# Gated attention: scores from dense keys in 64-row tiles, four-pair units, and block decays from relayed bf16 cumulated gates

**Profile.** One profiled execution on the slowest core, in us unless ns is written; L12 is line 12 of the kernel. 1 busy time (PEld: TensorE's weight loads), 2 busy tenths in 40 slices (PEclk: granted clock), 3 DMA queues, 4 the chain that ended last, 5 costly groups with the idle time before them and its releaser, 6 DMA issues. The chain is left out here.

```text
span 1320.5 us, 25209 instructions
## 1 busy us (share of the span) xinstructions
PE 903.3 (68%) x8236; PEld 630.0 (48%) x8236; DVE 793.5 (60%) x1615; ACT 551.3 (42%) x1205; POOL 577.6 (44%) x659
## 2 busy tenths in 40 slices
PE   0678878878787884209991959984577774506993
PEld 0345545545454462008871328833456554205882
DVE  5366776667676777202226129999999999600223
ACT  1456756567475661005441631015555551203441
POOL 3347466373645741353451000006777790072442
PEclk9989998899999996659995979997897888757997
DMA  2312304032140404027752690000001011015675
GB/s 70 127 46 85 127 5 129 2 129 70 62 129 2 129 3 194 24 73 183 201 153 79 197 216 1 1 0 0 0 0 64 0 32 33 3 52 150 195 203 165
DMA packets 129403, 110.08 MB, mean 83 GB/s; under 512 B 21984, under 2 KB 115104, under 8 KB 128928
## 3 DMA queue, kind: packets, MB, share of 16 engines
q1 hardware_dynamic: 123760, 98.08, 25.5%
q0 software_dynamic: 5120, 10.53, 2.3%
q10 hardware_dynamic: 432, 0.20, 0.1%
HBM read 64.01 MB, written 44.65 MB: 82 GB/s over the span
## 5 line engine op out<-in xcount | busy, mean ns | idle before, releaser
L583 DVE TENSOR_SCALAR a_mag<-a_pS 128x1024 int32<-128x1024 int32 (+1 forms) x192 | 182.1, 955 | 129.6 <-PE a_pS L767 128.6
L271 POOL TENSOR_TENSOR a_pw<-a_pw,a_decay 128x128 f32<-128x128 f32 (+1 forms) x192 | 121.4, 635 | 184.8 <-ACT a_pw L375 183.9
L375 ACT ACTIVATE a_pw<-a_mag,a_eps_a 128x1024 f32<-128x1024 f32 (+1 forms) x192 | 173.7, 928 | 65.1 <-DVE a_mag L583 64.8
L1053 POOL DMA_INDIRECT ys_dram<-f_yo,f_who x96 | 91.9, 957 | 129.0 <-DVE f_yo L1253 110.4
L1241 DVE TENSOR_SCALAR f_ysT<-f_bY,f_b2s 128x256 f32<-128x256 f32 x48 | 23.2, 484 | 176.0 <-PE f_bY L1341 174.6
L795 PE MATMUL a_pOff<-a_pw,a_vo 128*18 128x64 f32 x3584 | 125.3, 224 | 0.0
L1600 POOL TENSOR_TENSOR d_pb_p<-d_Q,d_s_sb 128x512 f32<-128x512 f32 x32 | 37.3, 1166 | 196.1 <-ACT d_s_sb L1700 196.1
L767 PE MATMUL a_pS<-a_qf,a_kf 128*128 128x128 bf16 (+7 forms) x512 | 98.2, 295 | 10.6 <-issue 7.1
L795 PEld LDWEIGHTS a_pOff<-a_pw,a_vo 128*18 128x18 f32 x3584 | 103.9, 101 | 0.0
L2073 PE MATMUL d_c<-d_pb_p,d_ident 128*128 128x256 f32 x256 | 72.1, 451 | 46.3 <-POOL d_pb_p L1606 46.3
L1045 POOL DMA_INDIRECT xs_dram<-f_xa,f_pos x64 | 61.7, 964 | 93.6 <-DVE f_pos L1226 74.7
(11 more groups left out here) (333 smaller groups left out, 1897.6 us busy)
## 6 DMA issues: line engine op xcount, KB each, us to landing
parts_scratch<-a_parts SPq DMA_DIRECT2D x32, 384.0 KB, 3.9
f_w1s<-in_L_ffn_w_dram SPq DMA_DIRECT2D x48, 256.0 KB
f_w2s<-in_L_ffn_w_dram SPq DMA_DIRECT2D x48, 256.0 KB
a_kc<-parts_scratch SPq DMA_DIRECT2D x8, 1024.0 KB, 6.6
a_qf<-parts_scratch SPq DMA_DIRECT2D x8, 1024.0 KB, 9.2
xs_dram<-blank SPq DMA_DIRECT2D x12, 516.0 KB, 5.2
f_xs<-xs_dram SPq DMA_DIRECT2D x48, 129.0 KB, 2.3
parts_scratch<-a_parts SPq DMA_DIRECT2D x16, 256.0 KB, 4.3
```

The source lines that it names most:

```text
L271: pool.tensor_tensor(own, own, decay[:, k, m, pairs_of(hf, qs), :], ALU.mult)\
L375: act.activation(pw[:, n % 4, 0:N], mag[:, n % 3, 0:N], ACT.Square, bias=eps_a[:, 0:1])\
L583: dve.tensor_scalar(mag[:, n % 3, 0:2 * N].bitcast(I32).rearrange("p (l t) -> p l t", l=2), pS[:, 2 * (n % 2):2 * (n % 2) + 2, 0:N].bitcas ...
L1053: pool.indirect_dma_start(ys_dram[f][:, :], bass.IndirectOffsetOnAxis(ap=who[:, q, a:a + 1], axis=0), yo[:, q, a, :], None).then_inc(ys_ou ...
```

**Timings so far.**

| | before |
|---|---|
| time, median of 3 runs | 1319.91 us (1317.05 to 1323.99) |
| the profiled execution, its time | 1322.38 us |
| its span | 1320.5 us |
| PE, DVE, ACT, POOL busy, whole span | 903.3, 793.5, 551.3, 577.6 us |
| PE busy in 290 to 350 us (60 us of attention) | 48.57 us |
| DVE, ACT, POOL busy in the same 60 us | 41.74, 37.29, 37.15 us |
| PE busy in 230 to 290 and 350 to 410 us | 49.34 and 47.39 us |
| granted TensorE clock in 290 to 350 us | 1.00 |

**Reference program.**

```python
x = x + attention(layernorm(x), W)          # the layer that is changed
x = x + ffn(layernorm(x), ...)
x = x + delta_rule(layernorm(x), ...)
x = x + ffn(layernorm(x), ...)

def attention(x, W):                        # 16 heads of 8 channels
    q, k, v, gates = split(x @ W.T)
    log_G = cumsum(log_sigmoid(gates), axis=1)
    S = Q @ K.T                             # per head, 512 x 512
    Z = 2 * log(abs(S) + 1e-7) + log(1 / sqrt(8)) + log_G[t] - log_G[s]
    P = exp(where(t >= s, Z, -inf) - rowmax)
    return (P @ V) / sum(P)
```

**Change tried.**

- Scores: the keys stay dense (`kf` as it comes from memory). For each pair two matmuls of 64 rows and 64 columns, one per head, replace one of 128 by 128. VectorE's `expand` and the zeroed `kf` go.
- Units: always four pairs, one key block, and a range of at most four query blocks; still 24 a batch. Only a unit whose range begins at its own key block has a diagonal multiply (16 of 24).
- Decay inside a block: the cumulated log gates are made by one more float32 matmul, split into three bf16 parts, sent through memory by DMA into two layouts, and one bf16 matmul of 30 rows gives the difference of "here" and "there". GpSimd's `ramps` go. The mask matmul stays.
- `with Fori(...)` over batches becomes a Python loop in all engines; one activation table set is loaded ahead; `values` on ScalarE is split in two; the places between the units at which the steps of the next batch and the finishing steps are issued are moved.

```diff
+KC = 6 + 3 * NP
-        kc = sb("kc", [P, NP, T], BF16)
-        kf = sb("kf", [P, 2, NP, NM, 2, L], BF16)
+        kf = sb("kf", [P, 2, NP, T], BF16)
+        here = sb("here", [KC, NM, P], BF16)
+        there = sb("there", [KC, NP, NM, L], BF16)
+        BLOCKS = [part for m in range(NM) for part in
+                  ([(m, m, m + 4 - m // 2), (m, m + 4 - m // 2, NM)] if m < NM // 2 else [(m, m, NM)])]
         def unit(n):
             hf, r = divmod(n, HU)
-            if r < NM:
-                return hf, r // 2, (2 * (r % 2), 2 * (r % 2) + 1)
-            return hf, r - NM // 2, (0, 1, 2, 3)
+            return (hf,) + BLOCKS[r]
-        TURN, QK, VALUES, SUMS, DECAY, EXPAND = 4, 6, 10, 15, 16, 18
-        FIN = (1, 3)
+        TURN, QK, VALUES, SUMS, DECAY = 7, 9, 12, 16, 22
+        FIN = (3, 5)
+        def decay_pair(n):
+            i = (n - DECAY) % NU
+            return (2 * i, 2 * i + 1) if i < NM // 2 else ()
...
+            def cumulated(bb):
+                sp.wait_ge(s["cum_split"], 4 * bb + 5)
+                sp.dma_start(cums[0].rearrange("q a m c -> (a m) q c"), cum3[:, :, :]).then_inc(s["cum_out"], 16)
+                sp.dma_start(cums[1].rearrange("q a m c -> q (a m c)").rearrange("q (x a m t) -> (a m) q x t", x=2, a=NP, m=NM),
+                             cum3[:, :, :].rearrange("p q (x t) -> p q x t", x=2)).then_inc(s["cum_out"], 16)
+                sp.wait_ge(s["cum_out"], 32 * bb + 32)
+                sp.wait_ge(s["decay_ps"], NM * bb)
+                sp.dma_start(here[6:KC, :, :], cums[0].rearrange("q a m c -> (q a) m c")).then_inc(s["cum_in"], 16)
+                sp.dma_start(there[0:6, :, :, :].rearrange("r a m t -> r (a m t)"),
+                             cums[1].rearrange("q a m c -> q (a m c)").rearrange("q (x f) -> (q x) f", x=2))\
+                    .then_inc(s["cum_in"], 16)
+                sp.wait_ge(s["cum_in"], 32 * bb + 32)
...
-            with sp.Fori(1, B - 2, 2) as b:
+            for b in range(1, B - 2, 2):
...
-            def ramps(bb, m, first=False):
-                pool.tensor_tensor(ramp[:, m % 2, :, :],
-                                   tri[:, :].unsqueeze(1).broadcast_to([P, NP, L]),
-                                   logg[:, 0:64].rearrange("p (a m) -> p a m", m=NM)[:, :, m:m + 1]
-                                   .broadcast_to([P, NP, L]), ALU.mult).then_inc(s["ramp_done"], 1)
             def batch(b, k, last=False):
                 for n in range(NU):
-                    diagonal(b, n, k)
+                    if on_diagonal(n):
+                        diagonal(b, n, k)
-                    if DECAY - 2 <= n < DECAY - 2 + NM:
-                        ramps(b + 1, n - DECAY + 2)
...
+            act.preload_act_table_set("natural_log_exp_and_others")
+            def cum_high(bb):
+                act.activation(cum3[:, 0, :], M0[0:64, 192:320], ACT.Copy).then_inc(s["cum_split"], 1)
+            def cum_mid(bb):
+                act.activation(cum3[:, 1, :], cum_r[:, :], ACT.Copy).then_inc(s["cum_split"], 1)
...
+            def cum_rest(bb):
+                dve.tensor_tensor(cum_r[:, :], M0[0:64, 192:320], cum3[:, 0, :], ALU.subtract)\
+            def cum_low(bb):
+                dve.tensor_tensor(cum3[:, 2, :], cum_r[:, :], cum3[:, 1, :], ALU.subtract)\
-            def expand(bb, k, par, first=False):
-                dve.tensor_copy(kf[lo:hi, k, :, :, par, :].rearrange("p a m t -> p (a m) t"),
-                                kc[lo:hi, :, :].rearrange("p a (m t) -> p (a m) t", t=L))\
...
+                pe.matmul(M0[0:64, 192:320], logg[:, 0:64], upto[:, :], start=True, stop=True)
...
             def decay_sums(bb, m):
-                pe.wait_ge(s["ramp_done"], NM * bb + m + 1)
+                pe.wait_ge(s["cum_in"], 32 * bb + 32)
-                pe.matmul(M[:, :], after[:, :], ramp[:, m % 2, :, :].rearrange("p a t -> p (a t)"),
+                pe.matmul(M[:, :].rearrange("p (a t) -> p a t", t=L), here[:, m, :], there[:, :, m, :],
                           start=True, stop=False)
             def scores(b, k, n):
-                for l, Q in enumerate(qs):
+                for Q in range(4):
                     p = 2 * Q + hf
-                    half = len(qs) // 2
-                    at = width(m) * (l % half)
-                    ins = pe.matmul(pS[:, 2 * (n % 2) + l // half, at:at + width(m)], kf[:, k, p, m, :, :].rearrange("p x t -> p (x t)"),
-                                    qf[:, k, p, L * m:T], start=True, stop=True)
+                    at = L * (end - first) * (Q % 2)
+                    for par in range(2):
+                        lo, hi = L * par, L * par + L
+                        ins = pe.matmul(pS[lo:hi, 2 * (n % 2) + Q // 2, at:at + L * (end - first)],
+                                        kf[lo:hi, k, p, L * m:L * m + L], qf[lo:hi, k, p, L * first:L * end],
+                                        start=True, stop=True)
             def attend(b, k, n):
-                pe.wait_ge(s["pdg_done"], NU * b + n + 1)
+                if first == m:
+                    pe.wait_ge(s["pdg_done"], ND * b + diagonals(n))
+                else:
+                    pe.wait_ge(s["sq_done"], NU * b + n + 1 + AHEAD_MAG)
```

More of the change, by code:

```diff
@@ L60, in sem @@
             return ctx.enter_context(nc.semaphore(name))
+        cums = [nc.dram_tensor(f"cum_scratch{i}", [3, NP, NM, P], BF16, kind="Internal").ap() for i in range(2)]
         scratch = nc.dram_tensor("parts_scratch", [2, 2, P, NPARTS, T], BF16, kind="Internal").ap()
@@ L176, in features @@
                     .then_inc(s["feat_q"], 16)
+            def cumulated(bb):
[10 more added lines that the diff above has]
+                sp.wait_ge(s["cum_in"], 32 * bb + 32)
             features(0, 0)
+            cumulated(0)
             def batch(b, k, last=False):
@@ L184, in batch @@
                     features(b + 1, 1 - k)
+                    cumulated(b + 1)
             batch(0, 0)
-            with sp.Fori(1, B - 2, 2) as b:
+            for b in range(1, B - 2, 2):
                 batch(b, 1)
@@ L201, in step @@
                 pool.wait_ge(s["c_step"], st)
-            for t, val in ((ident, 0.0), (ident_b, 0.0), (upto, 0.0), (after, 0.0), (same, 0.0), (tri, 1.0),
-                           (never, 0.0), (zeros, 0.0)):
+            for t, val in ((ident, 0.0), (ident_b, 0.0), (upto, 0.0), (same, 0.0), (never, 0.0), (zeros, 0.0)):
                 step(pool.memset(t[:, :], val))
@@ L212, in _ @@
             for h in range(2):
-                for t in (upto, after, same):
+                for t in (upto, same):
                     step(pool.memset(t[L * h:L * h + L, L * h:L * h + L], 1.0))
@@ L228, in _ @@
             pool.memset(guard[:, 3:4], 0.0).then_inc(s["consts"], 1)
+            step(pool.memset(here[:, :, :], 0.0))
+            step(pool.memset(there[:, :, :, :], 0.0))
+            for q in range(3):
+                step(pool.affine_select(out=here[:, :, :].rearrange("p m (x t) -> p m x t", x=2),
+                                        in_=here[:, :, :].rearrange("p m (x t) -> p m x t", x=2),
+                                        compare_op=ALU.not_equal, fill=1.0, base=-2 * q,
+                                        pattern=[[0, NM], [-1, 2], [0, L]], channel_multiplier=1))
+                step(pool.affine_select(out=there[:, :, :, :].rearrange("p a m t -> p a (m t)"),
+                                        in_=there[:, :, :, :].rearrange("p a m t -> p a (m t)"),
+                                        compare_op=ALU.not_equal, fill=-1.0, base=-6 - NP * q,
+                                        pattern=[[-1, NP], [0, NM * L]], channel_multiplier=1))
+            pool.wait_ge(s["c_step"], st)
+            pool.sem_inc(s["cum_split"], 1)
             pool.wait_ge(s["guard_step"], 2)
@@ L269, in diagonal @@
                 pool.wait_ge(s["decay_sb"], NM * b + m + 1)
-                own = pw[:, sl, 0:len(qs) * width(m)].rearrange("p (l t) -> p l t", l=len(qs))[:, :, 0:L]
-                pool.tensor_tensor(own, own, decay[:, k, m, pairs_of(hf, qs), :], ALU.mult)\
+                own = pw[:, sl, 0:4 * L * (hi - lo)].rearrange("p (l t) -> p l t", l=4)[:, :, 0:L]
+                pool.tensor_tensor(own, own, decay[:, k, m, hf:NP:2, :], ALU.mult)\
                     .then_inc(s["pdg_done"], 1)
-            for m in range(NM):
-                ramps(0, m, first=True)
             for j in range(NM - 1):
@@ L289, in _ @@
             batch(0, 0)
-            with pool.Fori(1, B - 2, 2) as b:
+            for b in range(1, B - 2, 2):
                 batch(b, 1)
@@ L321, in split_mid, with values @@
                 act.activation(parts[:, t, 1, :], rest[:, t, :], ACT.Copy).then_inc(s["split_mid"], 1)
-            def values(bb, k, first=False):
+            def values(bb, k, q, first=False):
                 act.wait_ge(s["gate_sb"], 4 * bb + 3)
@@ L331, in values @@
                     act.wait_ge(s["vo_done"], 7 * (bb - 1))
```

(106 more changed lines are left out.)

53 lines of the change are left out of this document (24 added, 29 removed).

**After the run.** The kernel now needs 1.4% more time.

| | before | after |
|---|---|---|
| time, median of 10 runs | 1320.18 us | 1338.27 us (1330.59 to 1347.16) |
| ratio after to before | | 1.0144 (1.0116 to 1.0172) |
| the profiled execution | 1322.38 us | 1343.09 us |
| its span | 1320.5 us | 1341.2 us |
| last residual add of attention | 501.8 us | 519.2 us |

A forecast was written before the change was run, and what follows sets the result against it. TensorE was taken as the nearest thing to a bound in attention; savings of 6 + 4 less costs of 1.5 + 0.5 gave 8 us a batch, 64 us in eight, so 1320 - 64 = 1256 us. Predicted 1254 us, range 1215 to 1290.

The forecast's parts named there:

- busy share of 48.6 of 60 us: Attention stage: TensorE, the nearest thing to a bound, taken as some 46 us of matmul and 10 us of gaps a batch.
- sum of the steady batches: Attention batches: 6 + 4 - 1.5 - 0.5 = 8 us saved a batch, 64 us in eight.
- Cheaper decays: Decays on TensorE: eight bf16 matmuls, about 3 us, replace 9.0 us of float32 matmuls, saving 6 us a batch.
- Shorter waits: TensorE's waits for the diagonal multiply, finishing sums and loop branch: 6.8 us a batch, of which 4 counted as saved.
- Scores in 64-row tiles: Scores on TensorE: 192 matmuls a batch for 64, tile pairs side by side, 1.5 us more for extra weight loads.
- The relay of the gates through memory: Two short DMA trips before the decays, with about six units (12 us) to hide in: 0.5 us more a batch.
- The first batch: Start of attention: it cannot hide the relay but loses ramps and expansion too, so no net change.
- The strongest way to a slower kernel: Attention: serial tiles add about 8 us a batch and the relay lands some 4 us late, 1330 us; slower given 0.07.

The follow-up runs named there:

- the stale relay: The changed kernel with constants built after the maximum over partitions and decays of batches 1 to 7 using the previous batch's relayed gates: 1292.20 us, ratio 0.9773.

**Why the prediction was wrong.**

The forecast was 1254 us (its sum gave 1256, 64 us faster); measured were 1338.27 us, 18 us slower. **The main cause is TensorE's clock: in every batch TensorE now stops for 1.9 us for GpSimd and for 3.7 us for the relayed gates, and from these stops on it runs at half clock, for 24 us in most batches. Keeping it busy through them gave back 40 us.** With 26 useless matmuls a batch put into those stops, and nothing arriving sooner, the kernel fell from 1.0059 to 0.9756 of the time before (from 1329.5 to 1289.5 us, with the constants moved in both). With the relay's wait taken away instead (decays from the previous batch's gates) it fell to 0.9773, and with that and the stop for GpSimd filled to 0.9546.

The runs put a size on 78 of the 82 us between the sum's 1256 us and the measured 1338 us: 11 us for the start (0.85 points of the time before, by moving the constants), 40 us for the clock (3.03 points, by filling the stops), and 27 us for the wait for the relay itself (2.10 points between the filled stops with and without that wait, 1289.48 and 1262.01 us). The last part is 3.8 us a batch (51.3 to 47.5), and the wait measured 3.7 us.

- **The forecast took TensorE's durations at the clock of the kernel before: this is the step that failed.** It read the busy share of 48.6 of 60 us as a bound from which work could be subtracted. The clock in the steady stage was 0.92 and 1.00 before, 0.74 after. TensorE's busy time fell only to 46.2 of 60 us, since what stayed became slower: the untouched mask matmul went from 379 to 606 ns in 250 to 310 us. This is shown by the two kinds of run that raised the clock; what exactly makes it fall is open, since some stops of the same length did not bring it down (last section). With the clock held at 1.00 a batch took 51.3 us, with the relay's wait gone as well and the clock at 0.91 it took 47.5; the forecast's batch was 56.3 - 8 = 48.3. So the sum of the steady batches comes out about right if TensorE stays at speed and does not wait for the relay.
- **Cheaper decays, bf16 in place of float32 matmuls, 6 us a batch: right at full clock.** Both decay matmuls together took 75.0 + 25.0 = 100.0 us before and 37.3 + 37.5 = 74.8 us after, 3.2 us a batch saved. With the clock held they took 54.0 us, 5.8 us a batch.
- **Shorter waits, 4 us a batch: mostly eaten by new ones.** In 230 us of steady batches (170 to 400 us) the wait for the finishing sums fell from 8.8 to 1.3 us, the loop's two stops of 3.6 us went, and the diagonal multiply kept 10.0 of 12.0 us. But the new places of the steps brought waits that the forecast had not looked for: 8.7 us before the gate sums (which the profile puts down to no releaser) and 5.0 us before the values (0.9 us in the kernel before).
- **Scores in 64-row tiles, 1.5 us more a batch: measured 2.7 (98.2 to 119.5 us in eight batches), and 0.7 with the clock held (104.1 us).** That the two tiles of a pair run side by side was right: in the kernel before, dense tiles and straight code alone gave 0.9838, with 101.6 us for the scores.
- **The relay of the gates through memory, "mostly hidden, 0.5 us": this term was mis-sized too; the relay was late by 3.7 us a batch** ((39.4 - 13.3)/7, all waits less the first batch's). The forecast gave it six units or 12 us; the split is only ready at 288.3 us and the decays are wanted at 293.2, 5 us later, and the relay took 8.8 us, 5.9 of them until its writes had landed. They were issued while 2 MB of features were being loaded at 348 GB/s (287 to 290 us). That this load delays them is read from the trace, and other batches point the same way: where the writes were issued 0.6 us behind the last load's issue (at 64.0 us), the reads of the relay could go after 8.3 us, and where they were issued 5.4 us behind it (at 404.5 us), after 4.2 us. Putting the relay ahead of the features was not tried.
- **The first batch, "nothing": the start came 11 us later.** Building the constant rows on GpSimd came ahead of a maximum over partitions on which VectorE waits in order. Moved behind it, the kernel gained 0.85%. The full diff has these eight instructions at that place (its shortened print leaves them out), but the forecast priced only the steps that repeat. Batch 0 also waits 13.3 us for its own relay and takes 2.9 us more than before (47.9 against 45.0).
- **The strongest way to a slower kernel was named half right**: 1330 us by serial tiles and a relay late by 4 us. The relay was late by just that; the tiles were not serial; the clock took their place. That the time came near 1330 us is luck.

The changed kernel ends its attention 17.4 us later in the trace, and the rest of the span is 3.3 us longer. Behind attention all traces of this study took between 817.6 and 823.3 us; the two lowest are changed kernels, so this part does not follow the change, and its spread is not explained. With GpSimd's ramps and the float32 matmuls put back into the changed kernel, two decays at a time, the time was that of before (0.9991), with 41.5 us of waiting for ramps; it does not say how much of the loss belongs to the relay.

The Trainium skill, "TensorE: Matmul & The Clock Gate", section "HAM oscillation — how this bites in real kernels", describes a kernel whose wait for data before every block lets the clock fall, so that "Every single K-tile" starts slow. The trace agrees: the clock was 0.50 from 293 to 314 us, and for 14 to 24 us in each of the batches between 170 and 380 us. The cure that the Trainium skill names there is to keep the work contiguous; here work without use kept the clock at 1.00.

**What to carry to other kernels.**

Before subtracting work from TensorE, look at what the work did for the clock: where the removal, or a new wait, opens a stop, price the stretch behind it at half speed, or fill the stop. A small transfer can be slow where large ones are on the DMA engines ahead of it (here 5.9 us until two writes of 48 KB had landed), so count its time from the moment its data are ready to the moment they are wanted, in the trace, not in units of the schedule. Constants built once on GpSimd cost the first batch what it waits for, and even behind that wait they can slow VectorE (0.28 to 2.69 us here).

**What the hardware showed that was not expected.**

- With the relay's wait gone, a stop of TensorE of 1.93 us, with 0.81 us of work in the 3 us around it, was followed by half clock for about 10 us, though TensorE was busy 3.00 of 3 us from 269 us on. In the changed kernel the half clock lasted from 291 to 315 us.
- The length of a stop does not settle it. The stop before the gate sums was 2.2 us in three kernels: in the changed one (until 281.2 us) and in the one with the stale relay and a filled stop (until 240.7 us) half clock followed, in the one with both stops filled (until 254.7 us) the clock stayed at 1.00. With the stale relay the clock fell at a stop of 0.85 us (until 279.2 us); in the kernel before it stayed at 1.00 around one of 2.0 us (until 268.5 us). What decides is open.
- 41.7 us of added matmuls took 40 us off the kernel.
- On GpSimd a select on 30 partitions x 4096 bf16 took 3.64 us, a memset of the same rows 3.51 us.
- VectorE's scaling of the weights took 0.28 us with GpSimd free, 2.69 us beside a memset of GpSimd, and 2.61 us beside the zeroing of keys in the kernel before.
